# Moving a feed-forward's weight folds and first item into the last steps of a recurrence, on one core

**Profiler page.** The page is one execution under the profiler, slowest core; times in us unless marked ns, Lnnn a source line. Parts: engine busy times, 40 slices in busy tenths (PEclk is TensorE's granted clock), DMA queues, the critical chain, the costliest instruction groups (busy, mean ns, idle before and its releaser), DMA issues.

```text
span 1161.8 us, 25494 instructions
## 1 busy us (share of the span) xinstructions
PE 1062.6 (91%) x10006; PEld 764.4 (66%) x10006; DVE 711.6 (61%) x2080; ACT 557.6 (48%) x1427; POOL 425.5 (37%) x374
## 2 busy tenths in 40 slices
PE   5989999999989739999999899999999999999667
PEld 2647888888888624656556758676767676667335
DVE  4329889988997653122222666756675757575853
ACT  2447787788776514121213354545354545444321
POOL 1022212331321153001012555656575647574530
PEclk8689999999998769999999999999999999999879
DMA  9200000000000042200002100300030003002002
GB/s 341 103 1 1 3 0 0 0 0 0 1 2 1 2 102 95 118 1 0 1 1 62 30 19 21 73 19 19 21 73 20 19 22 72 20 19 93 1 1 73
DMA packets 24204, 42.15 MB, mean 36 GB/s; under 512 B 6576, under 2 KB 14768, under 8 KB 22704
## 3 DMA queue, kind: packets, MB, share of 16 engines
q1 hardware_dynamic: 24112, 40.87, 11.9%
HBM read 21.98 MB, written 2.10 MB: 21 GB/s over the span
## 4 chain that ended last, share of the span: by engine, by line
PE 54%; DVE 7%; ACT 2%; issue 1%; POOL 0%; DVEq 0%; ACTq 0%
PE quad L1657 9%; PE quad L1728 9%; PE bank L1770 7%; PE quad L1790 6%; PE bank L1773 5%; PE quad L1801 5%; PE bank L1670 5%; DVE norm_xn L1337 2%; PE quad L1736 1%; ACT act_probs L2020 1%; ACT act_probs L2027 1%; PE quad L1844 1%; PE bank L1689 1%; PE bank L1844 1%; DVE act_probs L2131 1%
## 5 line engine op out<-in xcount | busy, mean ns | idle before, releaser
L2378 POOL TENSOR_TENSOR act_probs<-act_probs,rden 128x512 f32<-128x512 f32 (+3 forms) x128 | 171.1, 1340 | 173.7 <-DVE rden L2150 173.6
L2020 ACT ACTIVATE act_probs<-act_probs,neg_max 128x256 f32<-128x256 f32 (+3 forms) x256 | 140.8, 552 | 86.8 <-DVE neg_max L2131 86.6
L1728 PEld LDWEIGHTS quad<-hT,ug_raw_switch 128*128 128x128 f32 x1024 | 120.0, 193 | 30.2 <-issue 18.3
L1728 PE MATMUL quad<-hT,ug_raw_switch 128*128 128x128 f32 x1024 | 131.7, 283 | 3.0 <-ACT act_probs L2027 2.2
L2131 DVE CUSTOM_DVE_ANT_0 act_probs<-bank,mask 128x256 f32<-128x256 f32 (+3 forms) x256 | 115.2, 486 | 7.2 <-PE bank L1773 6.9
L1657 PE MATMUL quad<-hT,ug_queries 128*128 128x512 f32 x256 | 113.6, 595 | 0.0
L1770 PE MATMUL bank<-ckvT,ug_queries 64*128 64x512 f32 (+3 forms) x512 | 105.0, 479 | 6.6 <-DVE neg_max L2131 6.6
L2150 DVE RECIPROCAL rden<-den 128x2 f32<-128x2 f32 x128 | 20.6, 161 | 119.8 <-ACT act_probs L2020 119.6
L2111 DVE SCALAR_TENSOR_TENSOR act_probs<-quad,ws_up,silu_keys 128x512 f32<-128x512 f32 x32 | 24.0, 751 | 102.7 <-ACT silu_keys L1985 102.7
L1657 PEld LDWEIGHTS quad<-hT,ug_queries 128*128 128x128 f32 x256 | 47.6, 190 | 55.3 <-issue 55.1
L1985 ACT ACTIVATE silu_keys<-quad,ws_gate 128x512 f32<-128x512 f32 x32 | 22.0, 687 | 125.4 <-PE quad L1657 125.4
(11 more groups left out here) (369 smaller groups left out, 2477.8 us busy)
## 6 DMA issues: line engine op xcount, KB each, us to landing
rope_swapped<-gate SPq DMA_DIRECT2D x120, 64.0 KB, 2.0
wmod<-in_wmod SPq DMA_DIRECT2D x2, 1536.0 KB, 9.9
x_pairs<-in_x SPq DMA_DIRECT2D x2, 1024.0 KB, 9.9
x_rows<-x_pairs SPq DMA_DIRECT2D x8, 256.0 KB, 5.0
wq_wo<-in_wq_nopeT SPq DMA_DIRECT2D x1, 2048.0 KB, 7.3
wq_wo<-in_wo SPq DMA_DIRECT2D x1, 2048.0 KB, 11.2
down_keys<-x_pairs SPq DMA_DIRECT2D x16, 128.0 KB, 2.3
ug_raw_switch<-in_switch_w SPq DMA_DIRECT2D x1, 2048.0 KB, 7.5
```

The costliest lines, as they stand in the source:

```text
L1728: mm = nc.tensor.matmul(out[:, P * i:P * i + P], w[:, kt, HP * half + i, :], k.hT[:, kt, b, cols], start=(kt == 0), stop=(kt == KT - 1))
L2020: nc.scalar.activation(tile, tile, ACT.Exp, bias=neg_max[:, r, e:e + 1], scale=-1.0, accum_out=den[:, r, e:e + 1])\
L2378: nc.gpsimd.tensor_tensor(tile, tile, rden[:, t % RING, :].unsqueeze(2).to_broadcast([P, 2, cols]), ALU.mult)\
```

**Old kernel.**

| | us |
|---|---|
| median of 3 runs | 1163.43 (1163.25 to 1165.26) |
| the profiled execution's own time | 1163.57 |
| its span in the profile | 1161.8 |
| TensorE busy | 1062.6 (91%) |
| VectorE (DVE) busy | 711.6 (61%) |
| ScalarE (ACT) busy | 557.6 (48%) |
| GpSimd (POOL) busy | 425.5 (37%) |

**Reference program.**

```python
# layer 0, attention: 8 chunks of 64 tokens, batches x heads = 8 matrices of 128x128 for each of w0, w1, w2
def step(carry, inp):
    ...                                          # gradients from chunk i, newtonschulz5 of each, then
    w0_ = w0_ + w0g                              # and w1_, w2_, each normalized by columns
    oi = silu(qi @ w0_) * (qi @ w2_) @ w1_
    return ((w0_, w1_, w2_), oi)
...                                              # rms norm by head, @ W_proj, x = x + ga * that
# layer 0, feed-forward
h = _layernorm(x) * (1 + cb) + sb
x = fwht(h * SU_ug) / SCALE                      # Hadamard transform over 256
x_up, x_gate = x @ W_up.T * ..., x @ W_gate.T * ...
x = silu(x_gate) * x_up                          # 1024 wide
x = fwht(x * SU_dp) / SCALE                      # Hadamard transform over 1024
x = x @ W_down.T * (Wscale_dp * SCALE)
```

**Patch.** The first norm's sums and its normalization go into the last step (on VectorE, in place of work that only earlier steps have), with its turnings on TensorE; the up and gate butterflies go to GpSimd behind the steps NCH - 3 and NCH - 2, the down butterflies behind the last step's GpSimd work; folds 0 to 2 stand behind the state turnings of step NCH - 2, folds 3 to 7 in and behind the last step. A new `finish` runs the last output with the eight `up` of the first item and folds 8 to 11 between its products, in other PSUM banks, and takes the output's root with GpSimd's power in place of ScalarE's table. Folded weights stay in the buffers in which they arrived; some buffers of the recurrence lie in ones of the feed-forward. The layer 1 attention weights are loaded right behind the moves of x. Helper methods whose bodies did not change (`gate`, `product`) are left out here.

```diff
+    k.silu_keys, k.act_probs = k.sbuf("silu_keys", [P, NKV * L]), k.sbuf("act_probs", [P, MT * L])
...
+    k.norms_of, k.ffn = Norms(k), FeedForward(k)
...
-        grads = sb("g_bf", [P, 2, Q, W], BF16)
+        grads = k.act_probs[:, 0:Q * W].bitcast(BF16).rearrange("p (n q w) -> p n q w", n=2, q=Q)
         g_bf, gT_bf = grads[:, 0], grads[:, 1]
-        w_sq = grads[:].rearrange("p n q w -> p (n q w)").bitcast(F32).rearrange("p (q w) -> p q w", q=Q)
-        a_bf, q_bf, y_bf, yT_bf = (sb(n, [P, Q, W], BF16) for n in ("a_bf", "q_bf", "y_bf", "yT_bf"))
+        w_sq = k.act_probs[:, 0:Q * W].rearrange("p (q w) -> p q w", q=Q)
+        a_bf = k.silu_keys[:, 0:Q * W // 2].bitcast(BF16).rearrange("p (q w) -> p q w", q=Q)
+        q_bf, y_bf, yT_bf = (sb(n, [P, Q, W], BF16) for n in ("q_bf", "y_bf", "yT_bf"))
+        down_spare = w_qkv[:].rearrange("p k n -> p (k n)")[:, 0:MT // 2 * D].rearrange("p (m d) -> p m d", d=D)
...
+                    elif ph == TURN_QK:
+                        if n == 0:
+                            pe.wait_ge(s["g_rooted"], t + 1)
+                        else:
+                            pe.wait_ge(norms.taken, norms.done(LN0B, 0))
+                        norms.turn(pe, LN0B, n, bank[7])
...
+                    elif ph == PROJECT_V and not more and n in (0, 2):
+                        if n == 0:
+                            pe.wait_ge(norms.taken, norms.done(LN0B, 1))
+                        else:
+                            pe.wait_ge(ffn.had_taken, 4)
+                        ffn.fold(pe, 3 + n // 2, bank[7])
...
-                turn_weight(t, 3)
-                turn_weight(t, 4)
-                if ahead:
-                    project_qk(1, [1])
-                turn_weight(t, 0)
-                turn_weight(t, 1)
+                if more:
+                    turn_weight(t, 3)
+                    turn_weight(t, 4)
+                    if ahead:
+                        project_qk(1, [1])
+                    turn_weight(t, 0)
+                    turn_weight(t, 1)
+                if more and not ahead:
+                    pe.wait_ge(s["qkv_taken"], 3 * (t + 2))
+                    for f in range(3):
+                        if f < 2:
+                            begin(QK_BANK[f], WN)
+                        ffn.fold(pe, f, bank[FOLD_BANK[f]])
+
+            def finish(t):
+                pe.wait_ge(ffn.had_taken, 5)
+                ffn.fold(pe, 5, bank[7])
+                for f, q in ((6, 5), (7, 2)):
+                    pe.wait_ge(taken[q], PH * t + WN)
+                    ffn.fold(pe, f, bank[q])
+                for q in (0, 1):
+                    pe.wait_ge(taken[q], PH * t + WN)
+                ffn.up(pe, 0, 0)
+                turn_weight(t, 3, TURN_BANK[3])
+                pe.wait_ge(ffn.had_taken, 7)
+                turn_weight(t, 4, TURN_BANK[4])
+                pe.wait_ge(s["proj_taken"], NCH)
+                turn_weight(t, 0, TURN_BANK[0])
+                turn_weight(t, 1, TURN_BANK[1])
+                pe.wait_ge(ffn.had_taken, 8)
+                pe.wait_ge(taken[3], PH * t + WN)
+                ffn.up(pe, 0, 1)
+                pe.wait_ge(taken[3], DONE)
+                turn_weight(t, 5, TURN_BANK[5])
+                pe.wait_ge(taken[4], DONE)
+                turn_weight(t, 2, TURN_BANK[2])
+                pe.wait_ge(s["q_moved"], NCH)
+                pe.wait_ge(taken[0], DONE)
+                for j in range(2):
+                    out_product(0, j)
+                ffn.up(pe, 0, 2)
+                pe.wait_ge(taken[1], DONE)
+                for j in range(2):
+                    out_product(1, j, at=7)
+                ffn.up(pe, 0, 3)
+                for q in (5, 2):
+                    pe.wait_ge(taken[q], DONE)
+                out_rows(t, 4)
+                ffn.up(pe, 0, 4)
+                pe.wait_ge(s["out_silued"], NCH)
+                ffn.fold(pe, 8, bank[6])
+                pe.wait_ge(s["out_hidden"], NCH)
+                ffn.fold(pe, 9, bank[7])
+                turn_out(t, 5)
+                ffn.up(pe, 0, 5)
+                project_out(t, 4)
+                for f in (10, 11):
+                    pe.wait_ge(ffn.had_taken, f - 1)
+                    ffn.fold(pe, f, bank[FOLD_BANK[f]])
+                ffn.up(pe, 0, 6)
+                ffn.up(pe, 0, 7)
...
-            for q in (0, 1, 3, 4):
-                pe.wait_ge(taken[q], PH * NCH)
-            pe.wait_ge(s["q_moved"], NCH)
-            pe.wait_ge(s["proj_taken"], NCH)
-            for m in range(2):
-                if m == 1:
-                    pe.wait_ge(s["out_silued"], NCH)
-                for j in range(2):
-                    out_product(m, j)
-            for q in (2, 5):
-                turn_weight(NCH - 1, q)
-            for q in (2, 5):
-                pe.wait_ge(taken[q], PH * NCH)
-            out_rows(NCH - 1)
-            turn_out(NCH - 1)
-            project_out(NCH - 1)
+            finish(NCH - 1)
...
+                if not more:
+                    for f in (5, 6):
+                        ffn.take_fold(act, f, bank[FOLD_BANK[f]])
...
+            def finish(t):
+                ffn.take_fold(act, 7, bank[FOLD_BANK[7]])
+                ffn.gate(act, 0, 0)
+                for q in (3, 4, 0, 1):
+                    take_weight(t, q, TURN_BANK[q])
+                ffn.gate(act, 0, 1)
+                for q in (5, 2):
+                    take_weight(t, q, TURN_BANK[q])
+                silu_out(t)
+                ffn.gate(act, 0, 2)
+                ffn.gate(act, 0, 3)
+                square_out(t, 4)
+                ffn.gate(act, 0, 4)
+                for f in (8, 9):
+                    ffn.take_fold(act, f, bank[FOLD_BANK[f]])
+                take_out(t, 5)
+                ffn.gate(act, 0, 5)
+                take_proj(t, 4)
+                for f in (10, 11):
+                    ffn.take_fold(act, f, bank[FOLD_BANK[f]])
+                ffn.gate(act, 0, 6)
+                ffn.gate(act, 0, 7)
...
+                else:
+                    dve.wait_ge(s["out_added"], NCH // 2 + 1)
+                    norms.sums(dve, LN0B)
...
+                else:
+                    norms.normalize(dve, LN0B)
...
+            def finish(t):
+                ffn.product(dve, 0, 0)
+                ffn.product(dve, 0, 1)
+                ffn.product(dve, 0, 2)
+                hidden_out(t, 7)
+                ffn.product(dve, 0, 3)
+                mean_out(t)
+                ffn.product(dve, 0, 4)
+                norm_out(t, 4)
+                for m in range(5, MT):
+                    ffn.product(dve, 0, m)
+
...
+            def invert_out(c):
+                pool.wait_ge(s["o_rooted"], c + 1)
+                nc.gpsimd.tensor_tensor(o_r[:], o_rt[:], k.neg_half[:, 0:U], ALU.pow).then_inc(s["o_inverted"], 1)
...
             def step(t, first=False, more=True, ahead=True):
+                if not more:
+                    norms.root(pool, LN0B)
...
-            with pool.Fori(2, NCH - 2) as t:
+            with pool.Fori(2, NCH - 3) as t:
                 step(t)
+            step(NCH - 3)
+            pool.wait_ge(k.ffn_in, N_FFN)
+            pool.wait_ge(s["h_copied"], NCH)
+            ffn.fly_up(pool, 0)
             step(NCH - 2, ahead=False)
+            ffn.fly_up(pool, 1)
             step(NCH - 1, more=False, ahead=False)
+            pool.wait_ge(s["qkv_summed"], 3 * NCH)
+            ffn.fly_down(pool, down_spare)
+            nc.gpsimd.tensor_tensor(k.gates[0][:], k.gates[0][:], k.ws_dp[:].unsqueeze(1).to_broadcast([P, B, D]), ALU.mult)\
+                .then_inc(ffn.down_flown, 1)
             add_out(NCH - 2)
+            invert_out(NCH - 1)
             add_out(NCH - 1)
...
+class FeedForward:
...
+    FOLDS = [(w, kt, hf) for w, hf, kt in ((0, 0, 0), (0, 0, 1), (0, 1, 0), (1, 0, 0), (1, 0, 1), (0, 1, 1), (1, 1, 0), (1, 1, 1))]
...
+    def fly_up(self, pool, w):
+        a, b = (self.w_ug[:, w, kt].rearrange("p (b c) -> p b c", b=B) for kt in range(KT))
+        self.k.nc.gpsimd.tensor_tensor(self.up_sum[w], a, b, ALU.add).then_inc(self.flown, 1)
+        pool.wait_ge(self.flown, 2 * w + 1)
+        self.k.nc.gpsimd.tensor_tensor(b, a, b, ALU.subtract).then_inc(self.flown, 1)
+
+    def fly_down(self, pool, spare):
+        add = self.k.nc.gpsimd.tensor_tensor
+        low, high = self.w_down[:, 0:self.SPLIT], self.w_down[:, self.SPLIT:MT]
+        add(spare, low, high, ALU.add).then_inc(self.down_flown, 1)
+        pool.wait_ge(self.down_flown, 1)
+        add(high, low, high, ALU.subtract).then_inc(self.down_flown, 1)
+        n = 2
+        for src, to, step in ((spare, low, 2), (high, spare, 2), (low, high, 1), (spare, low, 1)):
+            pool.wait_ge(self.down_flown, n)
+            if step == 2:
+                a, b, plus, minus = src[:, 0:2], src[:, 2:4], to[:, 0:2], to[:, 2:4]
+            else:
+                a, b, plus, minus = src[:, 0::2], src[:, 1::2], to[:, 0::2], to[:, 1::2]
```

(153 more changed lines are left out.)

199 lines of the change are left out of this document (107 added, 92 removed).

**Effect.** Faster: a run takes 2.9% less time than it did.

| | before | after |
|---|---|---|
| median | 1163.34 us (1162.15 to 1165.26, 4 runs) | 1129.35 us (1128.12 to 1133.85, 4 runs) |
| ratio | | 0.9713, 95% interval 0.9683 to 0.9743 |
| profiled execution | 1163.57 us, span 1161.8 | 1129.73 us, span 1127.9 |
| TensorE busy | 1062.6 us | 1050.0 us |
| mean granted TensorE clock | 0.948 | 0.964 |

The kernel is 34.0 us faster. The forecast was 1114 us with a range of 1106 to 1125: the measured time is 15 us above it and outside the range.

A forecast was written before the change was run, and what follows sets the result against it. Dependent hand-overs, not an engine, bound the stretch before the first down product: 29 us in place of 79, 3 us given back and 3 us begun early cancelling, so 1163.4 - 50 = 1113.4 us; predicted 1114 us, range 1106 to 1125.

The forecast's parts named there:

- The main cause of the gain: Last recurrent step to first down product: dependent hand-overs, not an engine, set the time; 29 us in place of 79.
- the size of the first item's up products: Work staying between last step and down product: 32 up matmuls at 0.436 us, 14 us.
- The Hadamard products left in the stretch: Work staying before the down product: four or five folds, 2 us.
- The last state was scaled 6.2 us later: Last step: the norm's VectorE operations and GpSimd's longer run beside the state squares give back 3 us.
- up work ran ahead of the scaled states: First turnings and up product begin some 3 us ahead of the interval, cancelling the 3 us given back.
- the hand-overs without work for TensorE: Between last step and down product: hand-overs that no filler covers, about 4 us.
- the output's products: Last output's products and turnings: 16 us before, an estimated 9 at full clock.
- Later stages: Behind the first down product: bound by TensorE, they keep their length.
- The four normalizations: Last step: 9.55 us before beside GpSimd's folds; a real danger, but GpSimd starts its folds only after 373 us.
- The strongest other side: Last step: 24 state squares and scalings each wait about 2.4 us for GpSimd, adding 58 us, 1171 us; slower 0.03.

**Why the prediction was right in its mechanism and missed by 15 us.**

**The main cause of the gain held.** The forecast said that between the last recurrent step and the first product with the down weights a chain of dependent hand-overs sets the time. Before, that stretch took 78.9 us (397.0 to 475.9), in which TensorE stood idle for 19.8 us and worked the rest at a mean clock of 0.79; what it waited for was the last output's hand-overs and then a serial preparation of norm, butterflies and Hadamard products. The change moves most of that preparation to before the end of the last step and puts the up products in the output's gaps: the stretch takes 36.4 us, with 2.4 us idle, at full clock. The down product began 36.3 us earlier (475.88 to 439.56 us), and the kernel became 34.0 us faster (1163.34 to 1129.35). With the up products put back behind the output, but the preparation left early, the kernel took 1140.24 us: 23.7 us of the gain stay without the up products in the gaps, and 10 to 11 us come with them. Of these 10 to 11 the traces show 5.9 us in the stretch itself; the rest lies ahead of it and in a drop of the clock some 190 us behind it, and may be the executions' own spread. The 23.7 us are put down to the preparation by what the trace shows; they also hold smaller parts of the change (the output's root on GpSimd, the first up ahead of the states) that weren't taken out one by one. A part of what the up products bring is clock: with the gaps left without them, 20 idle matmuls there let the work behind begin 1.4 us sooner, and the kernel took 2.8 us less.

**The step that failed: the size of the first item's up products.** The prediction counted "32 up matmuls at 0.436 us, 14 us". An up is four matmul calls in the source, and each of them is two matmul rows of 0.43 us in the trace, so the eight ups are 64 matmuls and 28 us, 14 more than forecast. The page of the kernel before had said so: its group of up matmuls is x256, and four items of eight ups leave eight to each. A run with half of every first-item up left out took 1120.67 us, 8.7 us less, and began its down product 7.8 us sooner, so this work does set the stretch's length, as forecast; what the forecast had wrong was how much there is.

**The other terms of the sum.** The Hadamard products left in the stretch are eight matmuls, 2 x 1.88 = 3.8 us in place of 2, miscounted in the same way. The last state was scaled 6.2 us later (397.0 to 403.2 us), where 3 us had been allowed: 3.4 us are the state squares that waited for GpSimd, and 1.0 us came with the three Hadamard products ahead of the step, which the sum had at nothing. Against these, 5.4 us of up work ran ahead of the scaled states in place of the 3 us forecast, the hand-overs without work for TensorE took 2.4 us in place of 4, and the output's products 8.5 in place of 9. In all 14 + 1.8 + 3.2 - 2.4 - 1.6 - 0.5 = 14.5 us; the down product came 13.7 us behind the 425.9 us that the forecast implies. The 0.8 us between the two are an estimate for rows whose ends overlap in the trace.

**Later stages did not quite keep their length.** The forecast had them unchanged. From the first to the third down product the kernel after takes 102.53 us, before 99.90. The second item's norm turning moved into the down product (1.0 us), and behind a gap of 2.53 us the clock was granted 0.83 where it had been 1.00, which cost 1.7 us in two rows.

**What was right.** The output's products at full clock were put at 9 us and take 8.5 (1.90 + 1.89 + 1.09 + 0.66 + 1.89 + 1.04, the last being the last eight turnings of the states, ahead of them). The four normalizations took 1.37 us in the last step, against 9.55 before, since GpSimd's butterflies had not begun, as argued.

**The strongest other side did not come.** It had 24 state squares and scalings of the last step, each waiting for a GpSimd operation of about 2.4 us, 58 us in all. The trace has 22 of them on VectorE (16 squares and 6 scalings). Only two squares waited most of an operation, 1.37 and 2.43 us in place of 0.28, and the four of that group cost 3.4 us. With GpSimd's work held back until the states were scaled, the last state was scaled at 396.0 us and the down product began 3.9 us sooner (1.4 of it from ahead of the step), but the kernel took 1131.94 us, no gain: in its trace the 32 first down matmuls lost 1.7 us at a lower clock, and a place around 625 us another 2.7. With ten idle matmuls added at the block's end it took 1127.63 us, against 1130.03 for the changed kernel on the same chip, a difference within the runs' spread.

**Left open.** The three first Hadamard products (six matmul rows, about 3.7 us of TensorE from 354.23 us) stand between the state turnings and the last step's first products. The step's first products came 4.2 us later behind them but ran at full clock, and the traces put the net cost at about a microsecond (the step's first squares of the gradients began at 365.26 us in place of 363.65, 0.6 us of it from before the step); the kernel with them elsewhere wasn't tried. Nor is it known why the clock falls behind one gap and not behind an equal one: each kernel has one trace (the changed one two), and the kernels' executions differ by some us among themselves.

**What to carry to other kernels.**

Before adding up what stays in an interval, take the count of rows from the page and divide it by the loops around it (x256 over 4 items and 8 products); one matmul call of the source can be several rows of the trace, and here that put 14 us where 28 stood. A serial preparation of the next stage is worth moving ahead of a chain of dependent hand-overs, and independent matmuls in that chain's gaps can pay twice, by the time that they fill and by the clock that they keep. When a local saving of some microseconds does not reach the end, follow the lead through both traces and compare the granted clock where it shrinks.

**What the runs showed of the hardware.**

**State squares on VectorE waited for GpSimd.** Squares of 0.28 us, from SBUF to SBUF, took 1.37 and 2.43 us, each ending within 0.2 us of the end of the GpSimd operation beside it, and 0.28 or 0.29 us again once GpSimd was held back. VectorE operations that read PSUM in the same stretch kept 0.63 to 0.69 us. The Trainium skill, page "SBUF — State Buffer", section "🔬 SBUF: two separate sides", calls the pair of ports that VectorE and GpSimd share an exclusive lock, held for the whole instruction. By that rule, the traces agree: 2.43 us beside a GpSimd operation of 2.40.

**Idle matmuls may pay.** With twenty of them in the gaps of the last output, 5.0 us of TensorE's time, a kernel took 2.8 us less, and its projection 1.98 us in place of 3.49. With ten of them at a block's end the 32 down matmuls behind took 7.14 us, where the kernel without them took 8.83; but kernels without idle matmuls there had 7.14 us too, so that one isn't shown.

**The clock is not the same behind equal gaps.** Behind 1.99 us of idling at the block's boundary, 32 down matmuls took 7.14 us in both traces of the changed kernel (from 439.56 and 439.97 us) and with the up products behind the output (447.19); they took 8.83 us with GpSimd held back (435.69), with half of each up left out (431.80), and with the twenty idle matmuls earlier on (445.31). It doesn't go with an early or a late start. Behind the second item's gap of 2.53 or 2.54 us, a turning and an up took 4.7 us in the kernel before and in the one with ten idle matmuls, and 6.4 in the six other traces. One kernel's executions go with it: 1128.12 us at a mean clock of 0.964 and 1133.85 at 0.958. The Trainium skill, page "TensorE: Matmul & The Clock Gate", section "What's actually happening", says that activity releases the throttle and that the point of the transition can differ between runs of one kernel. By that, executions of one kernel may differ in clock, and the two above do.
